# A graph kernel on one core: a quarter of the counting stage's one-hots made on ScalarE instead of VectorE

## The chip, the cores and the metric

The kernel runs on one core of a Trainium2 chip. Its metric is the device time of one execution, in microseconds, as the median of several runs. The engines of a core run their own instruction streams and meet only through semaphores: PE (TensorE, the matrix engine), DVE (VectorE), ACT (ScalarE), POOL (GpSimd) and SP, which issues most of the transfers.

## The reference

Four graph layers on 12,500 nodes of 128 features and 212,500 edges (100,000 drawn edges, their reverses, and one loop for each node), sorted by destination. Between the layers the features pass a layer norm and a rectification. Cut to what matters:

```python
edge_index = jnp.stack([src, dst])
h = relu(layernorm(x))
x = x + L0(h, edge_attr_20, edge_weight, src, dst)   # filter MLP on edge attributes, times h @ W.T gathered, segment sum, MLP
h = relu(layernorm(x))
x = x + L1(h, edge_index, edge_attr_32)              # gelu([h[src], h[dst], attr] @ W1 + b1) @ W2 + b2, segment sum by src
h = relu(layernorm(x))
x = x + (h + segment_sum(h[src], dst))
h = relu(layernorm(x))
x = x + L3(h, edge_attr_16, src, dst, ki, kj, ko, coeff)   # 64 products h[src][:, ki] * attr[:, kj] * coeff, into columns ko, segment sum
```

None of this names the work that the change touches. The kernel first sorts the edges by pairs of node blocks, and for that it counts them: how many edges go from each block of 128 nodes to each other block. With 12,500 nodes there are 98 blocks ("windows" in the code, `W`).

## The kernel before

The program is a row of stages (`program`), each a block of its own, and the engines meet at a barrier between two blocks. The first stage loads constants (`load_constants`). The second, `count_blocks`, is the one that changes; then come `order_edges` (each edge's row is sent to its place in a table in memory), and the stages of the four layers.

`count_blocks` holds the two node numbers of each edge as `m.keys`, 128 partitions by 1,664 columns (`T`) for each of the two keys. A column of 128 edges is a "tile", four tiles (`G`) are a group, and there are 416 groups. DVE shifts the keys right by 7 (line 401), which gives the block number, and casts it to float (line 403, `m.key_windows`). A key that only fills up the last columns is -1, and its block number is -1 too, which fits no block. Then, group by group:

- DVE (`make_onehot`, line 409) compares the 2 x 4 columns of block numbers with the row 0 to 97 (`m.iota_windows`, 98 float columns), and so makes 8 one-hot matrices of 128 x 98 as bfloat16, 784 elements for each partition, in one instruction. They go into one of 4 slots (`SLOTS`) of `oh`, named `count_onehot` in the profile.
- PE (`count`, line 423) multiplies for each of the 4 tiles the one-hot of the one key, transposed, by that of the other. All 1,664 products sum up in one bank of PSUM, `counts`, and are the 98 x 98 table of counts.

Two semaphores tie the engines together, in objects named `Steps`, which count groups: `after(q)` is the value when group q is done, `before_reuse(q, slots)` that at which group q may take its slot. PE waits for `onehot`, and DVE waits for `counted` before it takes a slot for the fifth group on. `Steps.start` adds the first value, so that the first groups find their wait satisfied. `in_step` writes the loop: each engine gets a list of (lead, function), and in step q each function is called with group q + lead, in the order of the list; four steps are the body of a hardware loop, with registers for what depends on q.

Beside this, in the same block, SP issues transfers that fill the table `edges_by_dst` with zeros (line 388), and POOL fills the tile of zeros and makes two rows of numbers (lines 393 to 395). ACT has nothing to do in this stage. The block after it, also in `count_blocks`, turns the counts into places, on DVE and PE, in a row of small dependent instructions. ACT's first instruction is in `order_edges`, line 698, and the activation table is loaded in front of it.

Of the kernel before, what the change touches and what calls it, by code (L numbers as in the profile page):

```python
# [21 lines left out]
ACT = mybir.ActivationFunctionType  # L22
AX = mybir.AxisListType

P = 128
F = 128
K = 4
G = K
SLOTS = 4
# [196 lines left out]
def in_step(eng, groups, slots, *stages):  # L226

    most = max(lead for lead, _ in stages)  # L230

    def step(q, at):
        for lead, emit in stages:
            if not isinstance(q, int) or 0 <= q + lead < groups:
                emit(q + lead, (at + lead) % slots)

    for q in range(-most, 0):
        step(q, q)
    looped = max(groups - most, 0) // slots * slots
    if looped:  # L240
        with eng.Fori(0, looped // slots) as turn:  # L241
            for k in range(slots):
                step(turn * slots + k, k)
    for q in range(looped, groups):
        step(q, q)
# [105 lines left out]
def count_blocks(nc, m, src_keys, dst_keys):  # L351

    W, T, NG = m.windows, m.edge_tiles, m.groups
    with ExitStack() as ctx:
        def sem(name):
            return ctx.enter_context(nc.semaphore(name))

        def sb(name, shape, dt=F32):
            return ctx.enter_context(nc.sbuf_tensor(name, shape, dt))

        keys_in, split, zeroed, iotas = sem("k_keys_in"), sem("k_split"), sem("k_zeroed"), sem("k_iotas")
        counted, onehot = Steps(nc, ctx, "k_counted", before=3), Steps(nc, ctx, "k_onehot")
        chain, turned, based = sem("k_chain"), sem("k_turned"), sem("k_based")
        started_ready, tabled = sem("k_started_ready"), sem("k_tabled")
        oh = sb("count_onehot", [P, SLOTS, 2, G, W], BF16)
        group_i, group_f = sb("group_i", [W, NG], I32), sb("group_f", [W, NG])
        started = sb("started", [W, NG], BF16)
        filled, chunks_i = sb("filled", [W, W], I32), sb("chunks_i", [W, W], I32)
# [9 lines left out]
        with nc.Block() as block:  # L378
            @block.sync
            def _(sp):  # L380
                sp.dma_start(m.keys[:, 0, :], dst_keys).then_inc(keys_in, 16)
                sp.dma_start(m.keys[:, 1, :], src_keys).then_inc(keys_in, 16)

                sp.wait_ge(zeroed, 1)
                flat, size = m.by_a[0:NG * P * K, :].rearrange("(p n) c -> p (n c)", p=P), NG * K * ROW
                for c in range(0, size, ZEROS):
                    n = min(ZEROS, size - c)
                    sp.dma_start(flat[:, c:c + n], m.zeros[:, 0:n]).then_inc(m.blanks_a, 16)
                m.blanked_a = 16 * -(-size // ZEROS)

            @block.gpsimd
            def _(pool):
                pool.memset(m.zeros, 0.0).then_inc(zeroed, 1)
                pool.iota(group_i[:, :], pattern=[[1, NG]], base=0, channel_multiplier=0).then_inc(iotas, 1)
                pool.iota(m.trash_i, pattern=[[1, T]], base=NG * P * K, channel_multiplier=T).then_inc(iotas, 1)

            @block.vector
            def _(v):

                v.wait_ge(keys_in, 32)  # L400
                v.tensor_scalar(m.shifted[:, :, :], m.keys, 7, None, ALU.arith_shift_right).then_inc(split, 1)
                v.wait_ge(split, 1)
                v.tensor_copy(m.key_windows, m.shifted[:, :, :]).then_inc(split, 1)
                v.wait_ge(split, 2)

                def make_onehot(q, k):

                    v.wait_ge(counted.sem, counted.before_reuse(q, SLOTS))
                    v.tensor_tensor(
                        oh[:, k, :, :, :],  # L410
                        m.key_windows[:, :, bass.ds(q * G, G)].unsqueeze(3).to_broadcast([P, 2, G, W]),
                        m.iota_windows[:, :].unsqueeze(1).unsqueeze(1).to_broadcast([P, 2, G, W]),
                        ALU.is_equal).then_inc(onehot.sem, 1)

                in_step(v, T // G, SLOTS, (0, make_onehot))

            @block.tensor
            def _(pe):
                def count(q, k):

                    pe.wait_ge(onehot.sem, onehot.after(q))
                    for j in range(G):
                        last = pe.matmul(counts[0:W, 0:W], oh[:, k, 0, j, :], oh[:, k, 1, j, :], start=False, stop=False)
                    last.then_inc(counted.sem, 1)

                pe.wait_ge(zeroed, 1)
                none = m.zeros.bitcast(BF16)[:, 0:W]
                pe.matmul(counts[0:W, 0:W], none, none, start=True, stop=False)
                counted.start(pe)
                in_step(pe, T // G, SLOTS, (0, count))  # L430
                pe.matmul(counts[0:W, 0:W], none, none, start=False, stop=True)
# [1430 lines left out]
def program(nc, out, nodes, edge_count, src_keys, dst_keys, edges, **w):  # L1862
    with ExitStack() as ctx:
# [3 lines left out]
        allocate(nc, ctx, m)  # L1867
        load_constants(nc, m, w)
        count_blocks(nc, m, src_keys, dst_keys)
        order_edges(nc, m, edges)  # L1870
        first_stats(nc, m)
# [59 lines left out]
```

## Time and profile before

| | |
|---|---|
| median of 3 runs | 11536.42 us (11532.36 to 11538.57) |
| the profiled execution's own time | 11486.53 us |
| its span, first to last instruction | 11484.7 us |
| PE, DVE, ACT, POOL busy, share of the span | 89%, 76%, 41%, 36% |
| counting stage, from DVE's first one-hot to its last | 46.84 to 415.3 us |
| granted TensorE clock over the span | 0.949 of full speed |

The shares are means over a dozen stages with different limits, so they say little on a change in one stage. The profiled execution was 50 us shorter than the median of the timed runs, with the same program; a sum in microseconds is made against the profiled execution, and what comes out is added to either.

How the views are read: in a timeline a row has the start in us, the length in us, engine, line, operation, out<-in, and the number of instructions merged into the row; in brackets, how long the engine sat idle before it and what released it. Where n instructions are merged, the length goes from the start of the first to the end of the last. Instructions on one engine overlap a little: the next starts before the last one's time is out, so the pace of a row of them is shorter than the duration of one.

### The profile page before, as it was taken

The numbers are of one execution on the slowest core, as the hardware profiler recorded it, in microseconds if no ns is written. First come the engines' busy times: TensorE is split into PE (matmuls) and PEld (weight loads), VectorE is DVE, ScalarE is ACT, GpSimd is POOL, SyncE is SP. The second block draws the span as 40 slices with busy tenths as digits, with TensorE's granted clock in tenths as the row PEclk, the third lists the DMA queues.
The fourth block names the chain that finished last, engine by engine and source line by source line (L and its number), as shares of the span: only waits on it lengthen the run. The fifth ranks groups of instructions, "written<-read, shape, count | busy, mean of one in ns | idle before, by whom it ended". The sixth has DMA issues, their size and how long they took to land. (4 is left out here: it accounts for less than half of the span.)

```text
span 11484.7 us, 316623 instructions
## 1 busy us (share of the span) xinstructions
PE 10196.0 (89%) x84580; PEld 9204.3 (80%) x84581; DVE 8779.1 (76%) x21124; ACT 4676.9 (41%) x11076; POOL 4151.4 (36%) x3960
## 2 busy tenths in 40 slices
PE   5788878768999999999999899997997768999998
PEld 3566666656888888997999899996886657889997
DVE  8866666657878777998666577777996669988886
ACT  0233333337888888005222377774440004440000
POOL 0377777771222222001444300000007760007773
PEclk9988888879999999999999999997999999999997
DMA  8255555553555555883666544432556673557775
GB/s 327 86 199 199 199 199 199 199 198 110 166 164 167 166 165 163 263 261 101 196 196 197 184 127 128 127 110 115 199 198 182 183 160 140 199 199 225 225 224 132
DMA packets 1226601, 2060.34 MB, mean 179 GB/s; under 512 B 155457, under 2 KB 598858, under 8 KB 1221434
## 3 DMA queue, kind: packets, MB, share of 16 engines
q1 hardware_dynamic: 991546, 1400.59, 36.6%
q0 software_dynamic: 235008, 659.20, 19.8%
q8 instruction: 21, 0.34, 0.0%
q14 instruction: 26, 0.21, 0.0%
HBM read 922.09 MB, written 1137.08 MB: 179 GB/s over the span
## 5 line engine op out<-in xcount | busy, mean ns | idle before, releaser
L725 POOL DMA_INDIRECT edges_by_dst<-segment_sums,o_index x1664 | 1625.4, 977 | 913.8 <-issue 486.4
L1730 POOL DMA_INDIRECT node_table<-h_by_src,d_index x568 | 626.9, 1104 | 2278.2 <-DVE d_index L1741 2156.3
L677 PE MATMUL o_look_ps<-node_table,o_onehot_t 98*128 98x196 f32 x3328 | 933.9, 410 | 422.7 <-DVE segment_sums L585 399.2
L1730 POOL DMA_INDIRECT node_table<-g_by_src,d_index x568 | 770.8, 1357 | 1060.5 <-DVE d_index L1741 826.9
L677 PEld LDWEIGHTS o_look_ps<-node_table,o_onehot_t 98*128 98x128 f32 x3328 | 576.2, 217 | 593.2 <-DVE segment_sums L585 394.6
L1244 POOL DMA_INDIRECT messages_by_src<-segment_sums,a_index x568 | 544.7, 959 | 1382.1 <-DVE segment_sums L1140 1380.6
L1426 POOL DMA_INDIRECT hidden_by_src<-segment_sums,c_index x568 | 543.2, 956 | 1362.6 <-DVE segment_sums L1378 1339.1
L1663 ACT ACTIVATE f_onehot_t<-f_onehot_t_ps 128x512 f32<-128x512 bf16 x1136 | 678.3, 597 | 830.4 <-PE f_onehot_t_ps L1639 830.4
L1401 PE MATMUL c_sum_ps<-node_table,segment_sums 128*128 x4544 | 909.3, 281 | 0.7 <-DMA segment_sums<-features_t 0.7
L1403 PE MATMUL c_sum_ps<-w_ef,segment_sums 70*128 70x128 f32 x4544 | 878.7, 274 | 0.0
L1627 DVE COPY f_out<-f_own_ps 128x512 f32<-128x512 f32 x1136 | 779.2, 686 | 119.5 <-PE f_own_ps L1648 119.4
L1801 PE MATMUL d_sum_ps<-node_table,d_onehot 128*128 128x128 f32 x4544 | 594.7, 283 | 247.6 <-DVE d_onehot L1747 199.6
L1618 DVE TENSOR_TENSOR f_onehot<-sloc_b,iota_from_bf 128x512 bf16<-128x512 bf16 x1136 | 774.1, 682 | 39.5 <-PEq L183 39.4
L916 ACT ACTIVATE u_sums<-segment_sums 128x128 f32 (+2 forms) x294 | 84.6, 291 | 1748.2 <-PEq L183 1613.0
L1214 ACT ACTIVATE segment_sums<-a_own_ps,a_rows_in 128x128 f32<-128x128 f32 x2272 | 647.5, 368 | 335.9 <-PE a_filt_ps L1192 335.3
L1801 PEld LDWEIGHTS d_sum_ps<-node_table,d_onehot 128*128 128x128 f32 x4544 | 542.0, 192 | 300.3 <-issue 153.8
L1747 DVE TENSOR_TENSOR d_onehot<-dloc_a,iota_from_bf 128x512 f32<-128x512 bf16 x1136 | 781.9, 688 | 0.5
L698 ACT ACTIVATE o_onehot_t<-o_onehot_t_ps 98x512 f32<-98x512 bf16 x416 | 248.4, 597 | 1189.8 <-PE o_onehot_t_ps L636 1174.9
L1378 DVE COPY segment_sums<-c_sum_ps 128x512 f32<-128x512 f32 x568 | 392.9, 692 | 408.5 <-PE c_sum_ps L1403 408.5
L1648 PE MATMUL f_own_ps<-segment_sums,f_onehot_t 128*128 x4544 | 639.3, 284 | 55.8 <-issue 55.3
L1403 PEld LDWEIGHTS c_sum_ps<-w_ef,segment_sums 70*128 70x128 f32 x4544 | 688.8, 191 | 0.0
L1648 PE MATMUL f_own_ps<-node_table,f_onehot_t 128*128 x4544 | 640.4, 284 | 53.9 <-issue 53.4
(209 smaller groups left out, 27696.2 us busy)
## 6 DMA issues: line engine op xcount, KB each, us to landing
b_rows_in<-messages_by_src SPq DMA_DIRECT2D x568, 258.0 KB
messages_by_src<-node_table SPq DMA_DIRECT2D x416, 352.0 KB
e_hidden<-hidden_by_src SPq DMA_DIRECT2D x568, 256.0 KB
h_by_src<-f_out SPq DMA_DIRECT2D x568, 256.0 KB
g_by_src<-f_out SPq DMA_DIRECT2D x568, 256.0 KB
hidden_by_src<-node_table SPq DMA_DIRECT2D x416, 349.5 KB
a_rows_in<-edges_by_dst SPq DMA_DIRECT2D x568, 146.0 KB
edges_by_dst<-node_table SPq DMA_DIRECT2D x40, 2048.0 KB, 50.3
```

The costliest lines, as they stand in the source:

```text
L677: pe.matmul(look_ps[k % 2][:, at:at + 2 * W], oh_t[:, k % SLOTS, j * P:(j + 1) * P], m.before_unit[:, k % 2, j, :, :].rearrange("d c s -> ...
L725: pool.indirect_dma_start(m.by_a, bass.IndirectOffsetOnAxis(ap=index[:, k, j:j + 1], axis=0), rows[:, k, j, :], None).then_inc(sent.sems[k ...
L1214: last = act.activation(own[:, b, j, :], own_ps[b][:, j * F:(j + 1) * F], ACT.Copy, scale=rows[:, k, j, C_WEIGHT:C_WEIGHT + 1])
L1401: pe.matmul(to, oh_t[:, k % 2, of], m.table[:, bass.ds(window, 1), :].rearrange("p w f -> p (w f)"), start=True, stop=False)
L1403: last = pe.matmul(to, feat_t[:, k, of], m.w1_ef[:, :], start=False, stop=True)
L1618: v.tensor_tensor(oh[:, k % 2, :, :], m.sloc_b[:, bass.ds(q, 1), :].rearrange("p g k -> p (g k)").unsqueeze(2).to_broadcast([P, G, P]), m. ...
L1627: v.tensor_copy(out[:, k, :], own_ps[k][:, 0:G * columns]).then_inc(taken.sem, 1)
L1648: last = pe.matmul(own_ps[k][:, j * columns:(j + 1) * columns], oh_t[:, k % 2, j * P:(j + 1) * P], table[:, bass.ds(window, 1), 0:columns] ...
L1663: act.activation(oh_t[:, k % 2, :], oh_t_ps[k % 2][:, :], ACT.Copy).then_inc(copied.sem, 1)
L1730: pool.indirect_dma_start(other[:, k, :, :].rearrange("p g c -> p (g c)"), None, source, bass.IndirectOffsetOnAxis(ap=index[:, k, :], axis ...
L1747: v.tensor_tensor(oh[:, k % 2, :, :], m.dloc_a[:, bass.ds(q, 1), :].rearrange("p g k -> p (g k)").unsqueeze(2).to_broadcast([P, G, P]), m. ...
L1801: last = pe.matmul(sum_ps[k % SLOTS][:, 0:columns], oh[:, b, j, :], of[:, j, :], start=j == 0, stop=j == G - 1)
```

## The change

In each group, DVE makes the one-hots of the first three tiles only (`on_dve`, 3 of 4): 588 elements in place of 784. Those of the fourth tile are made on ACT in two steps. `distance` takes the absolute value of block number less column number, with the block numbers as ACT's bias, one instruction of 98 elements for each key, into one of two slots of a new tile `far`. `make_onehot` of ACT rectifies one less that distance, 196 elements in one instruction, and writes them as bfloat16 into the fourth place of `oh`: 1 where the distance is 0, and 0 elsewhere.

Two new semaphores, `measured` and `near`, count these steps. `distance` for group q + 1 is issued ahead of `make_onehot` for group q. `distance` waits for `near`, with two slots: for group q + 1 it asks that the one-hot of group q - 1 is done. `make_onehot` waits for `measured` (its own distances) and for `counted` (PE has done with the slot). PE waits for `near` and for `onehot`.

```diff
         oh = sb("count_onehot", [P, SLOTS, 2, G, W], BF16)
+
+        on_dve = G - 1
+        far = sb("count_distance", [P, 2, 2, W])
+        measured, near = Steps(nc, ctx, "k_measured"), Steps(nc, ctx, "k_near", before=1)
@@
                     v.wait_ge(counted.sem, counted.before_reuse(q, SLOTS))
                     v.tensor_tensor(
-                        oh[:, k, :, :, :],
-                        m.key_windows[:, :, bass.ds(q * G, G)].unsqueeze(3).to_broadcast([P, 2, G, W]),
-                        m.iota_windows[:, :].unsqueeze(1).unsqueeze(1).to_broadcast([P, 2, G, W]),
+                        oh[:, k, :, 0:on_dve, :],
+                        m.key_windows[:, :, bass.ds(q * G, on_dve)].unsqueeze(3).to_broadcast([P, 2, on_dve, W]),
+                        m.iota_windows[:, :].unsqueeze(1).unsqueeze(1).to_broadcast([P, 2, on_dve, W]),
                         ALU.is_equal).then_inc(onehot.sem, 1)
 
                 in_step(v, T // G, SLOTS, (0, make_onehot))
+
+            @block.scalar
+            def _(act):
+                def distance(q, k):
+
+                    act.wait_ge(near.sem, near.before_reuse(q, 2))
+                    for key in range(2):
+                        last = act.activation(far[:, k % 2, key, :], m.iota_windows[:, :], ACT.Abs, scale=-1.0,
+                                              bias=m.key_windows[:, key, bass.ds(q * G + on_dve, 1)])
+                    last.then_inc(measured.sem, 1)
+
+                def make_onehot(q, k):
+
+                    act.wait_ge(counted.sem, counted.before_reuse(q, SLOTS))
+                    act.wait_ge(measured.sem, measured.after(q))
+                    act.activation(oh[:, k, :, on_dve, :], far[:, k % 2, :, :], ACT.Relu, scale=-1.0,
+                                   bias=m.ones[:, 0:1]).then_inc(near.sem, 1)
+
+                act.wait_ge(split, 2)
+                near.start(act)
+                in_step(act, T // G, SLOTS, (1, distance), (0, make_onehot))
 
             @block.tensor
             def _(pe):
                 def count(q, k):
 
+                    pe.wait_ge(near.sem, near.after(q))
                     pe.wait_ge(onehot.sem, onehot.after(q))
```

What stands on the engines: ACT's stream before, from its start. Its first row with work belongs to `order_edges`; `o_turned` and `o_matched` are semaphores of PE.

```order
L691 UNCONDITIONAL_BRANCH [waits barrier_Pool_Activation_PE_DVE_SP_release]
L698 ACT_TABLE_LOAD [waits o_turned,o_matched]
L698 ACTIVATE o_onehot_t<-o_onehot_t_ps 98x512 [waits o_looked]
L699 ACTIVATE node_table<-o_onehot_t_ps 98x512
```

ACT's stream now, from its start up to the second step of the loop (line 427 is in `distance`, 435 in `make_onehot`; an ISA row computes an address that depends on q; `k_near`, `k_measured` and `k_counted` are the semaphores above).

```order
L421 UNCONDITIONAL_BRANCH [waits barrier_Pool_Activation_PE_DVE_SP_release]
L427 ACT_TABLE_LOAD [waits k_split]
L427 ACTIVATE count_distance<-iota_windows,segment_sums 128x98 [waits k_near]
L427 ACTIVATE count_distance<-iota_windows,segment_sums 128x98
L241 UNCONDITIONAL_BRANCH
L241 ISA
L427 ISA [waits k_near]
L427 ACTIVATE count_distance<-iota_windows,segment_sums 128x98
L427 ISA
L427 ACTIVATE count_distance<-iota_windows,segment_sums 128x98
L435 ACTIVATE count_onehot<-count_distance,ones 128x2x98 [waits k_measured,k_counted]
L425 REGISTER_ALU
```

The load of the activation table has moved from the start of `order_edges` to the start of this stage. In each step the wait for `k_near` stands on the ISA row ahead of the first distance, directly behind the one-hot of the step before, which is the instruction that it waits for.

DVE's loop before, one step of it:

```order
L409 ISA [waits k_counted]
L409 TENSOR_TENSOR count_onehot<-segment_sums,iota_windows 128x784
L408 REGISTER_ALU
```

DVE's loop now, one step of it:

```order
L413 ISA [waits k_counted]
L413 TENSOR_TENSOR count_onehot<-segment_sums,iota_windows 128x2x294
L412 REGISTER_ALU
```

On DVE nothing moved; the one instruction is 588 elements wide.

## Rows read from the trace of the kernel before

**Rows 1.** Busy us (and instructions) in four stretches, then clock, DMA share, GB/s.
```profile
core 0: us, PE busy (x) PEld busy (x) DVE busy (x) ACT busy (x) POOL busy (x), PEclk, DMA share, GB/s
60.00:240.00 180.00, 115.53 (x812) 82.74 (x812) 180.00 (x205) 0.00 (x0) 0.00 (x0) 1.00 1.01 427
250.00:410.00 160.00, 102.75 (x724) 73.53 (x722) 160.00 (x182) 0.00 (x0) 0.00 (x0) 1.00 0.00 0
```
**Rows 2.** The one-hots' tile: ns min/median/max, first and last start; who waited.
```profile
L423 PE MATMUL counts<-count_onehot x1664: 282/284/322, 47.9 to 415.6; 128*98 128x98 bf16 x185
L409 DVE TENSOR_TENSOR count_onehot<-segment_sums,iota_windows x416: 968/969/976, 46.8 to 414.3; 128x784 bf16<-128x784 f32 x139
...
who waited for it (us, times):
  PEld counts L423: 206.4, 416
  PE counts L423: 139.3, 416
```
**Rows 3.** Timeline, counting's last steps and the start of the next block.
```profile
411.64 3.62 DVE L409 TENSOR_TENSOR count_onehot<-segment_sums,iota_windows 128x784 bf16<-128x784 f32 x4
411.78 0.57 PE L423 MATMUL counts<-count_onehot 128*98 128x98 bf16 x4 [0.32 <-DVE count_onehot L409]
...
415.32 0.41 PEld L423 LDWEIGHTS counts<-count_onehot 128*98 128x98 bf16 x4 [0.48 <-DVE count_onehot L409]
...
416.27 0.46 DVE L453 CAST group_f<-group_i 98x568 f32<-98x568 int32 x1 [1.00 <-PEq L378]
```
**Rows 4.** SP's own waits up to 600 us, longest of this stage.
```profile
SPq L378 <- PEq L378: 211.5, 1, 211.5
```
**Rows 5.** ACT groups, shapes apart: busy us, mean ns of one | idle before.
```profile
L789 ACT ACTIVATE segment_sums<-x_nodes,shift,rstd x98 | 37.8, 479 | 1.8 <-PEq L753 1.8
L784 ACT ACTIVATE std<-std,eps 128x98 f32<-128x98 f32 x4 | 1.5, 377 | 879.4 <-DVE std L770 879.3
L916 ACT ACTIVATE u_sums<-segment_sums 128x128 f32 x188 | 57.9, 309 | 60.7 <-PE u_turn L939 60.7
L916 ACT ACTIVATE u_sums<-segment_sums 128x64 f32 x96 | 24.5, 256 | 74.6 <-PE u_turn L939 74.4 <-issue 0.2
```
**Rows 6.** Timeline of ACT: the 98 activations of line 789 in a row.
```profile
7826.85 37.77 ACT L789 ACTIVATE segment_sums<-x_nodes,shift,rstd  x98 [1.83 <-PEq L753]
```
**Rows 7.** Timeline of DVE: casts at the start, a reduction and its follower later.
```profile
42.68 1.89 DVE L401 TENSOR_SCALAR node_table<-segment_sums 128x3328 int32<-128x3328 int32 x1 [6.93 <-DMA segment_sums<-in_src_keys]
44.60 1.90 DVE L403 CAST segment_sums<-node_table 128x3328 f32<-128x3328 int32 x1
...
1004.34 0.96 DVE L594 TENSOR_REDUCE o_found<-segment_sums 128x8 f32<-128x784 f32 x1
1005.21 0.15 DVE L620 TENSOR_TENSOR segment_sums<-o_chunk,o_found 128x4 f32<-128x4 int32 x1
1005.42 1.04 DVE L585 TENSOR_TENSOR segment_sums<-o_look_ps,o_onehot 128x392 f32<-128x392 f32 x2
```
**Rows 8.** Line 789's address operations on ACT's queue: ns min/median/max.
```profile
L789 ACTq FUSED_REGOPS  x477: 61/74/94, 2617.9 to 9548.7; - x159
```
**Rows 9.** Timeline, the start of `order_edges` on ACT and PE.
```profile
432.59 1.28 ACT L698 ACT_TABLE_LOAD   x1 [432.59 <-PE o_onehot_t_ps L636]
433.88 0.60 ACT L698 ACTIVATE o_onehot_t<-o_onehot_t_ps 98x512 f32<-98x512 bf16 x1
434.38 0.59 ACT L699 ACTIVATE node_table<-o_onehot_t_ps 98x512 bf16<-98x512 bf16 x1
...
435.02 0.67 PE L636 MATMUL o_onehot_t_ps<-ident_bf,o_onehot 128*98 128x128 bf16 x4 [2.05 <-ACT node_table L699]
```
**Rows 10.** Timeline of ACT in layer 0: activations that read PSUM with one bias or scale.
```profile
3001.01 1.14 ACT L1214 ACTIVATE segment_sums<-a_own_ps,a_rows_in 128x128 f32<-128x128 f32 x4 [0.59 <-PE a_filt_ps L1192]
3002.02 0.61 ACT L1222 ACTIVATE segment_sums<-a_hidden 128x512 f32<-128x512 f32 x1
```
**Rows 11.** A DVE group of half the one-hot's width: busy us, mean ns | idle before.
```profile
L585 DVE TENSOR_TENSOR segment_sums<-o_look_ps,o_onehot 128x392 f32<-128x392 f32 x832 | 432.2, 561 | 45.2 <-PE o_look_ps L679 26.0
```

## The prediction

> **What bounds the kernel now.** The change touches one stage, so I read the busy time of the engines in that stage first, then the rows of its tile, then the timeline at its two ends.
>
> In the counting stage DVE is busy all of the time, 180.00 of 180 us and 160.00 of 160 us, PE some 64% of it, ACT not at all. The transfers (the zeros for the table) are over by 250 us, and the second stretch has none [rows 1]. So nothing but DVE and what it feeds can set the end. The reader sees the same from PE's side: it waited at each of the 416 groups for the one-hots [rows 2].
>
> The pace: DVE starts its first one-hot at 46.84 us (the 46.8 of the row) and its last at 414.3, so 415 steps took 367.5 us, 0.8855 us each, while one instruction is 0.969 us; they overlap by 0.083 us [rows 2]. PE works for 0.57 us on a group of four and idles 0.32 us [rows 3]. The next block's first instruction comes 1.0 us after DVE's last one-hot [rows 3]. SP has been waiting for PE at the barrier for 211.5 us [rows 4]: what the stage gains or loses moves everything behind it, and no transfer is there to take it up.
>
> **The change part by part.**
>
> *DVE.* The instruction loses 196 of 784 elements. A DVE operation of 392 elements took 561 ns [rows 11] and this one 969, so 1.04 ns for each element, and 196 elements are 0.204 us. DVE's own step falls from 0.8855 to 0.681 us. If DVE still set the pace, that would be 415 x 0.204 = 85 us gained. It is worth only as much as ACT allows.
>
> *ACT.* A step has three activations: two distances of 98 elements with one bias pointer, and a one-hot of 196 with one. All read SBUF. Their prices:
>
> - One activation of 128 columns and no pointer takes 309 ns, one of 64 takes 256 [rows 5]: 0.83 ns for each column. With two pointers (line 789, 128 columns) it takes 479 ns, so a pointer costs 85 ns. One pointer and 98 columns are then 309 + 85 - 25 = 369 ns. The trace has that very shape once, line 784, with 377 ns [rows 5]. I take 0.369 to 0.377 us, and for the one-hot, 98 columns more, 0.450 to 0.458.
> - In a row without waits they overlap: 98 activations of line 789 took 37.77 us [rows 6], so one each (37.77 - 0.479) / 97 = 0.384 us, 0.095 less than its duration. From a distance to the next instruction it is then 0.274 to 0.282 us.
> - The first distance of a step waits for the one-hot of the group before last, and the order of the streams shows that this one-hot is the instruction directly ahead of it on ACT. So the overlap is lost there, and the whole 0.450 to 0.458 us of the one-hot counts, plus the time from its end to the start of what waited for it. Of that gap, DVE has two cases: 0.03 us where a cast waits for the operation before it (42.68 + 1.89 to 44.60), and 0.12 us where a product waits for a reduction through a queue operation (1004.34 + 0.96 to 1005.42) [rows 7]. Here the wait stands on an address operation, of which those of line 789 took 61 to 94 ns [rows 8], so I take 0.12 us, and 0.03 and 0.20 as ends.
>
> One step of ACT is 2 x 0.278 + 0.454 + 0.12 = 1.13 us; with the lower ends 0.548 + 0.450 + 0.03 = 1.03, with the upper 0.564 + 0.458 + 0.20 = 1.22. I take 1.12, a little to the lower side since line 784 ran after an idle time. Every one of these is above the 0.8855 us of DVE before. ACT becomes the bound, and DVE's shorter instruction only makes it wait for `counted`, four slots ahead of PE.
>
> *PE.* It now waits for two semaphores, ACT's coming last. Its work of 0.57 us for a group fits into 1.12 us. With a step that is longer by 0.23 us it idles more; should the granted clock, 1.00 in this stage [rows 1], fall for that, 0.57 us of work could about double and still be no longer than the step of ACT. I cost this at nothing, up to 0.6 us for the last group.
>
> *The ends.* The block numbers are ready at 44.60 + 1.90 = 46.50 us [rows 7]. ACT then loads its table, 1.28 us [rows 9], makes two pairs of distances (4 x 0.28) and the first one-hot (0.45), whose end is at about 49.4 us; DVE's first ended at 47.81. In the last step there is no distance: the last one-hot follows the one before it, which saves 0.8 us. So the last one-hot ends at 49.4 + 415 x 1.12 - 0.8 = 513.4 us, against 414.3 + 0.97 = 415.3 before: 98 us later. Against that, the load of the table no longer stands at 432.59 us, where PE waited 2.05 us for the copies behind it [rows 9]: 1.3 us back. The small dependent instructions between the stages do not change.
>
> Sum: +97 us. Against the profiled execution's 11486.5 us that is 11583.5; the median of the runs shown stands 50 us higher, and what is added is the same: 11536.4 + 97 = 11633 us. The known ends of the step, 1.03 and 1.22, give 415 x (1.03 - 0.8855) = 60 and 139 us, both less some 0.5 us for the ends, so 11596 to 11675.
>
> **A rule of the skill, beside it.** Two activations of line 789 overlap by 0.095 us [rows 5, 6]. The Trainium skill, "ScalarE: Activation LUTs", section "What ACT_TABLE_LOAD costs", says the same for activations back to back (about 93 ns), with 280 ns + 0.833 ns for each column for one bias pointer. By it three activations in a row would be 0.269 + 0.269 + 0.350 = 0.888 us, an estimate, which is DVE's old pace and so no change at all; it holds for instructions that do not wait for one another, and is the first rival below, whose numbers come from rows alone.
>
> **The rivals.**
>
> *The wait costs nothing.* If the distance overlapped with the one-hot that it waits for, or the wait were satisfied earlier than I think, the step would be 0.274 + 0.274 + (0.450 - 0.095) = 0.903 us. Then 415 x 0.018 = 7 us, and 7 - 0.5: 11543 us, no change that can be told. For it: the overlap is there in every row of activations [rows 6]. Against it: an instruction whose wait needs a result has never overlapped with it in the rows; on DVE the follower starts 0.03 to 0.12 us behind the end [rows 7].
>
> *ACT is quicker than its rows from SBUF say, and the kernel gets faster.* Four activations of 128 columns with one pointer that read PSUM took 1.14 us together, and the next began 1.01 us after the first [rows 10], so 0.25 us each, and 0.23 for 98 columns, 0.31 for 196. If the three instructions here came at that pace and the wait were free too, the step would be 0.77 us: 415 x (0.77 - 0.8855) = -48 us, 11488 us. Below 0.681 DVE takes over, and no more than 85 us can be had. It decides from a step of 0.88 us on. For it: only the latency of SBUF differs from PSUM, and a pipeline hides latency. Against it: both conditions must hold; with the wait as it is, even 0.23 + 0.23 + 0.45 = 0.91 us is over the old step.
>
> *More is lost than the one overlap.* If the address operation ahead of the second distance, or the one-hot's own two waits, held ACT too, so that all three run one after the other with 0.12 us between, the step would be 2 x 0.377 + 0.458 + 3 x 0.12 = 1.57 us, 415 x 0.685 = 284 us, 11820 us; with one more such gap, 1.12 + 0.095 + 0.12 = 1.34 us, +188, 11724 us. For it: a step on ACT has six or more queue operations. Against it: in the row of line 789 at least one such operation stands at every activation and hides within 0.384 us; the distances of group q were done a step earlier.
>
> **How the numbers follow.** ACT sets the pace at 1.03 to 1.22 us: 0.80, 11633 us. The wait is free or nearly so (a step under 0.94 us): 0.07, 11543. ACT quicker than 0.83: 0.05, 11488. More is lost: 0.08, 11724 and up. The range leaves out the last two and goes down to a step of 0.99 us (+43), since the prices of line 789 need not hold to the last 10%: 11578 to 11680. A measurement of this kernel tells about 0.2%, 23 us, from no change; that is a step of 0.83 or 0.94 us. Slower: 0.88. Within: 0.07. Faster: 0.05.
>
> **What would show it.** In the new profile, for the counting stage: ACT busy nearly all of the time and its pace 1.03 to 1.22 us from one-hot to one-hot; the distance 0.37 us, the one-hot 0.45; a gap of some 0.1 us ahead of the first distance of each step and none ahead of the other two; DVE's one-hot at about 0.765 us, DVE idle for a third of the time and released by PE; PE released by ACT, not DVE; the first instruction of the next block at about 514 us rather than 416.27; no load of the table ahead of line 698's successor. The rest of the program should keep its lengths. Wrong would be a pace of 0.90 us or less, DVE still busy all the time, or a later stage whose length changed by more than some us.

## The result, and the profile after

The changed kernel took 11642.18 us (median of 4 runs, 11638.79 to 11643.02) against 11537.34 for the kernel before: 104.8 us or 0.91% more, ratio 1.0091 with a 95% interval of 1.0074 to 1.0109. Forecast were 11633 us and +97.

The busy time in two stretches of the counting stage answers to [rows 1], with the same columns.

```profile
core 0: us, PE busy (x) PEld busy (x) DVE busy (x) ACT busy (x) POOL busy (x), PEclk, DMA share, GB/s
60.00:240.00 180.00, 90.00 (x636) 64.77 (x636) 122.61 (x159) 157.32 (x477) 0.00 (x0) 1.00 1.01 427
260.00:500.00 240.00, 120.02 (x848) 86.31 (x848) 163.11 (x212) 209.90 (x636) 0.00 (x0) 1.00 0.00 0
```

In 180 us the three engines now get through 159 groups, not 205. DVE is busy for 68% of the time, PE for 50%; ACT for 87%, and what ACT has idle is one gap in each step, shown below: 159 gaps of 0.14 us are 22 of its 22.7 idle us. The transfers still end before the stage does, and the granted clock is still 1.00.

The one-hots' tile, as in [rows 2] (ns min/median/max, first and last start):

```profile
L449 PE MATMUL counts<-count_onehot x1664: 282/284/322, 50.2 to 519.9; 128*98 128x98 bf16 x185
L413 DVE TENSOR_TENSOR count_onehot<-segment_sums,iota_windows x416: 764/772/773, 47.4 to 516.9; 128x588 bf16<-128x588 f32 x139
L435 ACT ACTIVATE count_onehot<-count_distance,ones x416: 441/442/443, 49.6 to 519.1; 128x196 bf16<-128x196 f32 x139
...
who waited for it (us, times):
  PE counts L449: 244.5, 415
  PEld counts L449: 236.3, 312
  DVE count_onehot L413: 149.6, 412
```

ACT's one-hots start from 49.6 to 519.1 us, 415 steps of 1.131 us each in the mean (1.134 in the loop; the last four are shorter); DVE's step before was 0.8855. DVE's instruction is 772 ns long (forecast 765), and DVE now waits, for 149.6 us in all.

Who waited for whom from 60 to 500 us (total, times, longest), and ACT's address operations of line 427 on its queue (ns min/median/max), as in [rows 8]:

```profile
PE counts L449 <- ACT count_onehot L435: 220.3, 388, 0.7
DVE count_onehot L413 <- PE counts L449: 140.7, 388, 0.5
```
```profile
L427 ACTq FUSED_REGOPS  x824: 52/54/75, 47.4 to 515.2; - x165
```

PE waits for ACT, and DVE for PE, because its four slots are full. Where ACT's time goes stands in its timeline, first in the loop, then behind it, in the last steps:

```profile
300.81 0.64 ACT L427 ACTIVATE count_distance<-iota_windows,segment_sums 128x98 f32<-128x98 f32 x2
301.36 0.44 ACT L435 ACTIVATE count_onehot<-count_distance,ones 128x196 bf16<-128x196 f32 x1
301.94 0.38 ACT L427 ACTIVATE count_distance<-iota_windows,segment_sums 128x98 f32<-128x98 f32 x1
...
517.76 0.44 ACT L435 ACTIVATE count_onehot<-count_distance,ones 128x196 bf16<-128x196 f32 x1
518.24 0.64 ACT L427 ACTIVATE count_distance<-iota_windows,segment_sums 128x98 f32<-128x98 f32 x2
518.79 0.44 ACT L435 ACTIVATE count_onehot<-count_distance,ones 128x196 bf16<-128x196 f32 x1
```

From pair to pair it is 301.94 - 300.81 = 1.13 us. The two distances and the start of the one-hot take 0.55 (301.36 - 300.81), the one-hot its whole 0.44 (to 301.80), and then 0.14 us pass until the next pair starts, at 301.94. In the last steps the loop's registers are gone, and the wait stands on the activation itself; there the gap is 518.24 - 518.20 = 0.04 us (rounded values; 0.032 in the trace), and the step 518.79 - 517.76 = 1.03.

The ends of the stage: the next block's first instruction on DVE, and the start of `order_edges` on ACT, as in [rows 3] and [rows 9].

```profile
520.58 0.46 DVE L479 CAST group_f<-group_i 98x568 f32<-98x568 int32 x1 [2.87 <-PEq L382]
```
```profile
536.95 0.60 ACT L724 ACTIVATE o_onehot_t<-o_onehot_t_ps 98x512 f32<-98x512 bf16 x1 [17.37 <-PE o_onehot_t_ps L662]
537.44 0.59 ACT L725 ACTIVATE node_table<-o_onehot_t_ps 98x512 bf16<-98x512 bf16 x1
```

From DVE's first one-hot to the next block's first instruction it was 416.27 - 46.84 = 369.4 us, and is 520.58 - 47.44 = 473.1: 103.7 us more. From there to the second copy it was 434.38 - 416.27 = 18.1, and is 537.44 - 520.58 = 16.9 us: the load of the table, 1.3 us, is out of the way. Net 102.5 us; DVE's first one-hot also starts 0.6 us later, so the second copy comes 537.44 - 434.38 = 103.1 us later, and 104.8 were measured. The difference of 1.7 us lies inside the interval of the measurement.

One thing in the two profiles does not fit: their spans differ by 11640.2 - 11484.7 = 155.5 us, not 104.8. The surplus lies in `order_edges`. Its end is seen by the first square root of the normalisation behind it:

```profile
L784 ACT ACTIVATE std<-std,eps x4: 377/377/377, 2615.7 to 9496.9; 128x98 f32<-128x98 f32 x4
```
```profile
L810 ACT ACTIVATE std<-std,eps x4: 377/377/377, 2763.5 to 9647.5; 128x98 f32<-128x98 f32 x4
```

That is 147.8 us later, of which the counting stage explains 104. The first experiment looks at the other 44.

### The profile page after: what moved, and what is told of

It is laid out like the page before. It is cut to its first block and busy times, and to the rows that moved or that the text cites. A ratio compares the mean times of both kernels' runs of the same rounds, so it can differ in the third digit from the quotient of the medians.

```text
span 11640.2 us, 320147 instructions
## 1 busy us (share of the span) xinstructions
PE 10229.8 (88%) x84580; PEld 9229.3 (79%) x84581; DVE 8729.6 (75%) x21124; ACT 5095.7 (44%) x12324; POOL 4207.8 (36%) x3960
## 5 line engine op out<-in xcount | busy, mean ns | idle before, releaser
L751 POOL DMA_INDIRECT edges_by_dst<-segment_sums,o_index x1664 | 1669.1, 1003 | 1017.5 <-DVE segment_sums L646 528.9
L1442 ACT ACTIVATE segment_sums<-c_onehot_t_ps 128x512 f32<-128x512 bf16 x568 | 339.1, 597 | 844.7 <-PE c_onehot_t_ps L1416 835.9
L1427 PEld LDWEIGHTS c_sum_ps<-node_table,segment_sums 128*128 128x128 f32 x4544 | 688.3, 191 | 1.1 <-issue 1.1
```

The source lines that it names most:

```text
L751: pool.indirect_dma_start(m.by_a, bass.IndirectOffsetOnAxis(ap=index[:, k, j:j + 1], axis=0), rows[:, k, j, :], None).then_inc(sent.sems[k ...
L1427: pe.matmul(to, oh_t[:, k % 2, of], m.table[:, bass.ds(window, 1), :].rearrange("p w f -> p (w f)"), start=True, stop=False)
```

## The experiments

**b_again: the kernel before, once more, with a profile.** No edit.

> The kernel before, once more, with a profile of its own. The counting stage took 369.4 us in the changed kernel's comparison (46.8 to 416.3) and the start of the block behind it moved by 104.3 us, but between the two profiled executions the stage order_edges is longer too, by 43.5 us (line 784's activation at 2615.7 against 2763.5 us). Theory: that has nothing to do with the change; the first profiled execution was 50 us under the median of its own kernel, since its 1664 scatters on POOL took 977 ns each in place of 1003. Then this profile shows about 1000 ns for them, a span of about 11535 us and line 784 at about 2659 us. Rival: the changed kernel slows the scatters; then they are at 977 ns here and the span is about 11485 us.

Measured: 11537.5 us, ratio 1.0 (0.9991 to 1.001). The groups of the 1,664 scatters (line, instruction, count; busy us, mean ns; idle), in the first profile of the kernel before, in this one, and in the changed kernel's:

```profile
L725 POOL DMA_INDIRECT edges_by_dst<-segment_sums,o_index x1664 | 1625.4, 977 | 913.8 <-issue 486.4
```
```profile
L725 POOL DMA_INDIRECT edges_by_dst<-segment_sums,o_index x1664 | 1668.9, 1003 | 914.0 <-issue 487.3
```
```profile
L751 POOL DMA_INDIRECT edges_by_dst<-segment_sums,o_index x1664 | 1669.1, 1003 | 1017.5 <-DVE segment_sums L646 528.9
```

The same kernel has 977 ns or 1003 ns, and 26 ns x 1664 is 43 us. The median of one scatter is 958 ns in both profiles, so it is the slower ones that differ. The square root's first start was at 2659.6 us here, as expected. The span was 11535.7 us; the changed kernel's stands 104.5 us above it. So the change does not slow the scatters. Such a difference exists between chips: in the last experiments below, on another chip, the scatters of all three kernels took 972 ns, and the kernel before ran in 11477.17 us, 60 us less than here. The first profile looks like one from a chip of that kind (its own time was 11486.53 us), which is inferred, not shown; what makes the scatters slower on one chip was not looked into.

**far4: four slots for the distances.** The distances of group q + 1 then wait for the one-hot of group q - 3, no longer for that of q - 1, which stands directly ahead of them.

```diff
-        far = sb("count_distance", [P, 2, 2, W])
-        measured, near = Steps(nc, ctx, "k_measured"), Steps(nc, ctx, "k_near", before=1)
+        far = sb("count_distance", [P, SLOTS, 2, W])
+        measured, near = Steps(nc, ctx, "k_measured"), Steps(nc, ctx, "k_near", before=3)
-                    act.wait_ge(near.sem, near.before_reuse(q, 2))
+                    act.wait_ge(near.sem, near.before_reuse(q, SLOTS))
```

(and `far` indexed by `k` in place of `k % 2`)

> The changed kernel with four slots for the distances in place of two, and near started by four: the first distance of a step then waits for the one-hot of three groups earlier, not for the instruction directly ahead of it. Theory (the step of 1.133 us is 2 x 0.275 + 0.442 + 0.14, of which the gap of 0.14 and the lost overlap of 0.095 belong to that wait): the step falls to 0.90 us, the gap is gone, ACT still bounds, the start of the next block comes at about 423 us, and the time is some 5 us above the kernel before, 11543 us; ratio to before 1.0005. Rival (ACT's queue operations hold it in any case, six per step): the step stays at 1.0 us or more and the kernel 45 us or more above the one before.

Measured: 11535.11 us, ratio 1.0 (0.9991 to 1.0009): the whole loss of 105 us is gone, and no gain is there. ACT's timeline in the loop:

```profile
200.44 0.47 ACT L435 ACTIVATE count_onehot<-count_distance,ones 128x196 bf16<-128x196 f32 x1
200.78 0.66 ACT L427 ACTIVATE count_distance<-iota_windows,segment_sums 128x98 f32<-128x98 f32 x2
201.32 0.47 ACT L435 ACTIVATE count_onehot<-count_distance,ones 128x196 bf16<-128x196 f32 x1
```

The step is 201.32 - 200.44 = 0.88 us. The distances start 0.34 us after the one-hot, before its 0.47 us are out. ACT has no idle time left, and DVE is busy for 87%:

```profile
60.00:240.00 180.00, 115.01 (x817) 83.16 (x817) 157.22 (x205) 180.00 (x613) 0.00 (x0) 1.00 1.01 427
```

So three activations back to back need as long as DVE needed for all four tiles. The rival, that queue operations hold ACT in any case, has fallen: they are still there (four in a step, six where the loop turns) and hide.

The length of an instruction says little in such a row. Here are ACT's one-hots of far4 from 60 to 80 us, and from 380 to 400 us:

```profile
L435 ACT ACTIVATE count_onehot<-count_distance,ones x23: 441/443/445, 60.1 to 79.5; 128x196 bf16<-128x196 f32 x23
```
```profile
L435 ACT ACTIVATE count_onehot<-count_distance,ones x24: 564/572/579, 379.6 to 399.9; 128x196 bf16<-128x196 f32 x24
```

They are 0.13 us longer at the end of the stage, and the step is 0.88 us at both ends. What lengthens them was not looked into. The pace has to be read from start to start; a busy share of 100% does not show how much work there was.

**dve_full: DVE's part of the change undone.** DVE makes all 784 elements again; ACT does its work into a spare tile, and PE waits for both.

```diff
-                        oh[:, k, :, 0:on_dve, :],
+                        oh[:, k, :, :, :],
-                    act.activation(oh[:, k, :, on_dve, :], far[:, k % 2, :, :], ACT.Relu, scale=-1.0,
+                    act.activation(spare[:, k, :, :], far[:, k % 2, :, :], ACT.Relu, scale=-1.0,
```

> The changed kernel, but DVE makes the one-hots of all four tiles again, 784 elements, and ACT's one-hot goes to a spare tile that nobody reads; PE still waits for both engines. Theory: ACT alone sets the pace, so that DVE's 0.20 us less of work is worth nothing: step 1.13 us, time as the changed kernel within 3 us, 11642 us. Rival: DVE and ACT hinder one another at SBUF, or DVE is near the bound by its waits: the step grows, by up to the 0.2 us that is put back (85 us).

Measured: 11640.42 us, ratio 1.0092 (1.0076 to 1.0107), within 2 us of the changed kernel. What was taken from DVE was worth nothing, and a DVE with a third more elements does not slow ACT: in the same 180 us there are the same 159 groups.

```profile
60.00:240.00 180.00, 90.10 (x636) 64.93 (x636) 154.96 (x159) 157.33 (x477) 0.00 (x0) 1.00 1.01 427
```

**swap: one-hot first, then distances.**

```diff
-                in_step(act, T // G, SLOTS, (1, distance), (0, make_onehot))
+                in_step(act, T // G, SLOTS, (0, make_onehot), (1, distance))
```

> The changed kernel with the order on ACT turned round: in each step the one-hot of group q first, then the distances of group q + 1. The wait for near is then satisfied, but the one-hot waits for the distances that stand directly ahead of it. Theory: the lost overlap and a gap move there and stay: one-hot to first distance 0.347, distance to distance 0.275, the second distance whole, 0.362, plus a gap. Since this wait stands on the activation itself and not on an address operation ahead of it, the gap is 0.03 to 0.05 us as in the last steps behind the loop; a step of 1.02 us, 11596 us, 45 us below the changed kernel. Rival: the gap of 0.14 us belongs to any wait on ACT in the loop; a step of 1.12 us, within 6 us of the changed kernel.

Measured: 11621.04 us, ratio 1.0073 (1.0058 to 1.0088), 21 us below the changed kernel; 45 were expected by the theory, under 6 by the rival. ACT's timeline:

```profile
199.69 0.46 ACT L435 ACTIVATE count_onehot<-count_distance,ones 128x196 bf16<-128x196 f32 x1
200.05 0.63 ACT L427 ACTIVATE count_distance<-iota_windows,segment_sums 128x98 f32<-128x98 f32 x2
200.78 0.46 ACT L435 ACTIVATE count_onehot<-count_distance,ones 128x196 bf16<-128x196 f32 x1
```

The step is 1.09 us. The one-hot now overlaps with the distances behind it (0.36 us from start to start, 0.46 long), and the gap has moved in front of the one-hot: 200.68 to 200.78, 0.10 us. The theory was right on the place, too low on the size. Behind the loop, where no address operations are left, the gap is about the same (501.40 to 501.49), so neither the loop nor the address operations make this gap:

```profile
500.41 0.46 ACT L435 ACTIVATE count_onehot<-count_distance,ones 128x196 bf16<-128x196 f32 x1
500.77 0.63 ACT L427 ACTIVATE count_distance<-iota_windows,segment_sums 128x98 f32<-128x98 f32 x2
501.49 0.46 ACT L435 ACTIVATE count_onehot<-count_distance,ones 128x196 bf16<-128x196 f32 x1
```

The one-hot has two waits. That for `counted` stands on the activation; that for its own distances stands on a row of its own ahead of it on ACT's queue:

```profile
L434 ACTq EVENT_SEMAPHORE  x416: 17/17/17, 50.3 to 502.5; - x139
```

The trace's nanoseconds show what the gap is made of. The row that carries the wait starts 30 ns after the end of the instruction that it waits for, and the activation starts 51 to 54 ns after the end of that row (medians). So with such a row the gap is some 80 ns and the length of the row. With three lengths of row it came out so each time; a run that changes nothing else was not made:

| what carries the wait | its length | gap, median | cases |
|---|---|---|---|
| the activation itself (changed kernel, behind the loop) | none | 32 ns | 3 |
| a wait row (swap) | 17 ns | 97 ns | 416 |
| an address operation (changed kernel) | 55 ns | 139 ns | 308 |
| the address operation where the loop turns (changed kernel) | 69 ns | 153 ns | 102 |

**mix3, mix2, mix2_1slot: ACT in three or two of every four groups.** These ran on the other chip, against its own runs of the kernel before. Semaphores count in steps that add up to 4 for each turn of the loop. The edit against far4, cut (ACT's two functions have the early return, and count their waits in the same way):

```diff
+        adds, upto_k = {0: 1, 1: 1, 2: 2}, {0: 1, 1: 2, 2: 4}     # mix2: {0: 2, 2: 2}, {0: 2, 2: 4}
+                    mine = on_dve if k in adds else G
-                        oh[:, k, :, 0:on_dve, :],
+                        oh[:, k, :, 0:mine, :],
+                    if k not in adds:
+                        return
-                    pe.wait_ge(near.sem, near.after(q))
+                    if k in adds:
+                        pe.wait_ge(near, q + (SLOTS + upto_k[k] - k))
```

> The kernel of far4 (four slots for the distances), but ACT makes the fourth tile's one-hots only in three of every four groups; in the fourth group DVE makes all eight one-hots. Theory (ACT's three activations overlap now and take 0.882 us for a group, DVE's instruction takes 0.688 us of its time for three tiles and 0.886 for four): DVE is the bound again, with (3 x 0.688 + 0.886) / 4 = 0.737 us for each group, ACT has 3 x 0.882 / 4 = 0.66. The stage gets 416 x (0.8855 - 0.737) = 62 us shorter than before, all of it seen in the whole: 11475 us, ratio 0.9946. Rival 1: the equal pace of far4 and the kernel before (0.882 and 0.886 us) is no chance but a bound that neither engine sets (PE with its waits, or the slots): the step stays at 0.88 us and the time at 11537 us. Rival 2: what the stage gives is given back in order_edges, since its scatters on POOL are paced by something else: stage shorter by 62 us, whole by clearly less.

Measured: 11412.09 us against 11477.17, 65 us less, ratio 0.9942 (0.9929 to 0.9956). The expected 11475 us was reckoned from the first chip's 11537; what compares is the 62 us less. The tile's rows, who waited from 60 to 340 us, and the busy time:

```profile
L415 DVE TENSOR_TENSOR count_onehot<-segment_sums,iota_windows x416: 764/875/1133, 47.2 to 351.5; 128x588 bf16<-128x588 f32 x104, 128x784 bf16<-128x784 f32 x35
L441 ACT ACTIVATE count_onehot<-count_distance,ones x312: 441/457/460, 49.4 to 349.6; 128x196 bf16<-128x196 f32 x156
...
PEld counts L456 <- DVE count_onehot L415: 123.8, 381, 0.5
...
60.00:240.00 180.00, 139.87 (x986) 100.31 (x986) 180.00 (x247) 175.89 (x560) 0.00 (x0) 1.00 1.01 426
```

DVE starts its one-hots from 47.2 to 351.5 us, 304.3 / 415 = 0.733 us each (expected 0.737); it is busy all the time again, and PE waits for it. Its lengths grow here as ACT's did in far4 (up to 1133 ns), at an even pace. Both rivals fall: the pace of 0.88 us was no bound of PE or the slots, and nothing was given back in `order_edges`. This version beats the kernel before, and by that also the changed kernel, which was not run on this chip.

> As mix3, with ACT in two of every four groups. Theory: DVE bounds, (0.688 + 0.886) / 2 = 0.787 us for each group, 41 us less than before, 11496 us, ratio 0.9964. Rivals as for mix3: no change at 11537 us.

Measured: 11433.06 us, 44 us less than before, ratio 0.9962 (0.9948 to 0.9975); 41 less were expected. DVE's step is (372.0 - 47.0) / 415 = 0.783 us:

```profile
L415 DVE TENSOR_TENSOR count_onehot<-segment_sums,iota_windows x416: 765/870/972, 47.0 to 372.0; 128x588 bf16<-128x588 f32 x70, 128x784 bf16<-128x784 f32 x69
```

The edit of mix2_1slot, against mix2:

```diff
-        far = sb("count_distance", [P, SLOTS, 2, W])
+        far = sb("count_distance", [P, 2, W])
-                    act.wait_ge(near, q + (upto_k[k] - k))
+                    act.wait_ge(near, q + SLOTS)
```

> As mix2, but the distances have one slot, so that the first distance of a group waits for the one-hot that stands directly ahead of it on ACT, as in the changed kernel. Theory: the wait costs only where ACT sets the pace. ACT has 1.57 us for two groups and needs 1.13: the time is that of mix2 within 3 us, 11496 us. Rival: the wait by itself delays PE or DVE; 10 us or more above mix2.

Measured: 11431.25 us, ratio 0.996 (0.9945 to 0.9975), the same as mix2. Waiting for the one-hot ahead costs nothing where ACT has time.

## Why the prediction was right

It was right in sign and mechanism, and 8 us low in size. That the sum came so close is in part luck: two of its errors cancel.

- *DVE bounded, and the loss passes whole to the end.* Shown. mix2 and mix3 make DVE's step shorter by 0.10 and 0.15 us, and the kernel is 44 and 65 us faster; 103 us more up to the second copy are 105 in the whole.
- *ACT's durations.* Forecast 0.369 to 0.377 us for a distance and 0.450 to 0.458 for a one-hot; measured 0.362 and 0.442. The pace from a distance to what follows was given as 0.274 to 0.282; it is 0.275 (0.55 for two). The prices came from activations with two pointers and with none, at other widths, and held within some 4%.
- *The lost overlap and the gap.* The gap was taken from a DVE row with a wait ahead of a queue operation, 0.12 us; it is 0.139, and 0.153 once in four steps, 0.142 in the mean. So the gap was 0.022 us too low, and the activations, 2 x 0.278 + 0.454 = 1.01 against 0.55 + 0.442 = 0.99, some 0.018 too high; the sum of 1.13 came out at 1.134. The term mis-sized is the 1.12 that was taken in its place, "a little to the lower side": 415 x 0.014 = 6 us. far4 shows what the wait was worth: 1.134 - 0.882 = 0.25 us a step, and 107 us in the whole. The prediction gave a step six or more queue operations; there are four, and six where the loop turns.
- *The ends.* Forecast was DVE's or ACT's last one-hot 98 us later, with 1.3 us back for the table. The last one-hot ended at 519.1 + 0.44 = 519.5 us, not 513.4, and so 104.2 us later than before; 1.25 us came back.
- *The first rival*, with the wait free, was priced at a step of 0.903 us and 11543 us. far4 is that kernel: 0.88 us and 11535.11 us. The Trainium skill's rule for such rows ("ScalarE: Activation LUTs", "What ACT_TABLE_LOAD costs") gives an estimate of 0.888 us, nearer than mine, which used the longer durations. In far4 it holds, with 0.88 us; in the changed kernel, where one activation waits for another, it does not, with 1.13.
- *The rival of a faster kernel* needed a pace as from PSUM, 0.23 us for 98 columns; from SBUF it is 0.27 even without the wait. *The rivals of three serial activations* (1.57 us) and of one more gap (1.34) fell as well: only one of three overlaps is lost.
- *Read wrongly:* nothing in the sum, but the profiled execution of before was 50 us quicker than the timed runs, most likely one of the quicker chip. Adding the change to either was right; subtracting the two spans gives 155 us.

## What to carry to other kernels

Before work is moved to an idle engine, sum what a step takes there, from start to start, and compare that with the whole step of the engine that bounds now, not with the part that it is relieved of: here 0.20 us were taken off DVE and 1.13 us put on ACT, over a bound of 0.8855. A double buffer whose wait asks for the instruction directly ahead of it on the same engine is no double buffer; two more slots were worth 107 us. Turning the order round (swap) moved the wait to another instruction and gave back only 21 us. And when the helper's pace just equals the old bound, give it a smaller share: three of four groups turned no gain into 65 us.

## What the runs showed of the hardware

- On ACT, a wait for the instruction directly ahead costs more than the lost overlap. The gap goes by the row that carries the wait: 32 ns if that is the activation itself, 97 ns if it is a wait row of 17 ns ahead of it, 139 and 153 ns if it is an address operation of 55 and 69 ns. The same address operations hide where nothing is waited for (far4, a step of 0.88 us).
- In a long row without waits the recorded lengths can grow while the pace stays: ACT's one-hot in far4 from 443 to 572 ns (medians at 60 to 80 and 380 to 400 us), at 0.88 us a step. DVE's in mix3 grew in the same way.
- ACT's pace was the same, 159 groups in 180 us, beside a DVE that made 588 or 784 elements. DVE's one-hot of 784 elements was 0.969 and 0.964 us long alone (before and b_again) and 0.975 us beside ACT (dve_full), all medians.
- The same program took 11537 us on one chip and 11477 on another. Of those 60 us, some 51 fit the 1,664 scatters of POOL, 1003 ns each in the mean against 972 in another version's profile on the second chip.
